# Where the attention layers of a five-layer graph network wait for their next rows, and where their Q products and Q copies stand

### Which function is being tuned?

```python
def attention_masked(x, adj):            # first layer, 12 heads of 32
    q, k, v = heads(x @ Wq + bq), heads(x @ Wk + bk), heads(x @ Wv + bv)
    s = q @ k.T / sqrt(32) + beta * adj
    return softmax(where(adj > 0, s, -9e15)) @ v

def attention_biased(x, adj):            # fourth layer
    q, k, v = heads(x @ Wq.T), heads(x @ Wk.T), heads(x @ Wv.T + bv)
    s = q @ k.T / sqrt(384) + 2 * adj    # rows with only zeros are taken out
    return (softmax(s) @ v) @ Wo.T + bo

def convolution(h, adj):                 # layers 2, 3 and 5
    d = softmax(h @ h.T / sqrt(384)) * adj
    a = d / (d.sum(-1) + 1e-10)
    c = upper(a) @ (h @ Wl.T + bl) + diag(a) * (h @ Ws.T + bs) + lower(a) @ (h @ Wr.T + br)
    return relu(layernorm(c) * gain + shift)

x = layernorm(x + attention_masked(x, adj))
x = layernorm(x + convolution(convolution(x, adj), adj))
x = layernorm(x + attention_biased(x, adj))
x = layernorm(x + convolution(x, adj))
```

### What was edited?

Three things change, and no arithmetic. In the second attention TensorE waits for the next rows just ahead of the Q products, behind the weighting, the first scores and the mixing, instead of at the start of the step. In the first attention six of the nine matmuls of the first Q block stand ahead of the weighting, and the last three go behind the mixing. On ScalarE, in the first attention, the copies of Q's first half come after one group of exponentials instead of two, and those of its second half after two; in the second attention the order of ScalarE's work is the same as before.

```diff
-                    for n, (a, b, c) in enumerate(steps):
+                    for n, (a, b, c) in list(enumerate(steps))[part[0]:part[1]]:
...
-                def opening_qk(s, weight, in_psum, frees, first=False, blocks=range(C)):
-                    for m in blocks:
+                def opening_qk(s, weight, in_psum, frees, first=False, parts=((0, 3 * C),) * C):
+                    for m, part in enumerate(parts):
+                        if part[0] == part[1]:
+                            continue
                         half, n = m // 2, m % 2
-                        if n == 0:
+                        if n == 0 and part[0] == 0:
...
                     ahead = opening and main and ph["masked"]
-                    if opening:
+                    whole, none, some = (0, 3 * C), (0, 0), 6
+                    if ahead:
                         pe.wait_ge(xT_hi_ready, i + 2 + P0)
                         pe.wait_ge(xT_lo_ready, i + 2 + P0)
-                    if ahead:
-                        opening_qk(o, 0, q_in_psum, q_free, start, (0,))
+                        opening_qk(o, 0, q_in_psum, q_free, start, ((0, some), none, none))
...
-                    if opening:
-                        opening_qk(o, 0, q_in_psum, q_free, start, (1, 2) if ahead else range(C))
+                    if ahead:
+                        opening_qk(o, 0, q_in_psum, q_free, start, ((some, 3 * C), whole, whole))
+                    elif opening:
+                        pe.wait_ge(xT_hi_ready, i + 2 + P0)
+                        pe.wait_ge(xT_lo_ready, i + 2 + P0)
+                        opening_qk(o, 0, q_in_psum, q_free, start)
...
                     if main:
-                        exps(I, 0, (0, 1))
+                        exps(I, 0, (0,))
                     if ph["masked"]:
                         if opening:
-                            opening_q(J, o, (0, 1))
+                            opening_q(J, o, (0,))
+                        if main:
+                            exps(I, 0, (1,))
+                        if opening:
+                            opening_q(J, o, (1,))
                         if main:
                             exps(I, 0, (2, 3))
                             exps(I, 1, (0, 1))
                     else:
                         if main:
-                            exps(I, 0, (2,))
+                            exps(I, 0, (1, 2))
```

More of the change, by code:

```diff
@@ L407, in await_weight, with wide @@
                     pe.wait_ge(w_lo_ready, blocks_before(ph["p"]) + C * n + c + 1)
-                def wide(dst, s, weight, m, first=False):
+                def wide(dst, s, weight, m, first=False, part=(0, 3 * C)):
                     xT = {"hi": xT_hi[s], "lo": xT_lo[s]}
                     steps = [(a, b, c) for c in range(C) for a, b in (("hi", "hi"), ("hi", "lo"), ("lo", "hi"))]
-                    for n, (a, b, c) in enumerate(steps):
+                    for n, (a, b, c) in list(enumerate(steps))[part[0]:part[1]]:
                         if first and (a, b) == ("hi", "hi"):
@@ L418, in wide @@
                     return last
-                def opening_qk(s, weight, in_psum, frees, first=False, blocks=range(C)):
-                    for m in blocks:
+                def opening_qk(s, weight, in_psum, frees, first=False, parts=((0, 3 * C),) * C):
+                    for m, part in enumerate(parts):
+                        if part[0] == part[1]:
+                            continue
                         half, n = m // 2, m % 2
-                        if n == 0:
+                        if n == 0 and part[0] == 0:
                             for free, count in frees[half]:
                                 hold(pe, free, count)
-                        last = wide(PROJ_BANKS[half][:, n * G2:(n + 1) * G2], s, weight, m, first and m == 0)
+                        last = wide(PROJ_BANKS[half][:, n * G2:(n + 1) * G2], s, weight, m, first and m == 0, part)
                         if m != 0:
```

### What does the profiler show before the change?

One profiled execution on the slowest core, in us unless ns is written; L12 is line 12 of the kernel. 1 busy time (PEld: TensorE's weight loads), 2 busy tenths in 40 slices (PEclk: granted clock), 3 DMA queues, 4 the chain that ended last, 5 costly groups with the idle time before them and its releaser, 6 DMA issues. The chain is left out here.

```text
span 2657.4 us, 72016 instructions
## 1 busy us (share of the span) xinstructions
PE 2493.9 (94%) x20544; PEld 2335.1 (88%) x20544; DVE 2296.5 (86%) x8795; ACT 1669.8 (63%) x5713; POOL 814.1 (31%) x1516
## 2 busy tenths in 40 slices
PE   7999999989999999999999888888888888999998
PEld 6888888879999999999999877877888888999998
DVE  5998888879998889999998777777777778999998
ACT  5888888874444445555555665666666665555555
POOL 1111111111111112443333444434444443333333
PEclk9999999999999999999999988989999999999999
DMA  5233322324333334434444322122221222444442
GB/s 133 70 80 80 76 74 69 80 71 106 70 69 69 69 69 124 98 96 99 96 98 110 81 60 57 43 60 59 58 54 48 59 60 71 100 99 99 99 99 78
DMA packets 636298, 211.71 MB, mean 80 GB/s; under 512 B 513008, under 2 KB 636144, under 8 KB 636144
## 3 DMA queue, kind: packets, MB, share of 16 engines
q1 hardware_dynamic: 636144, 210.19, 32.7%
HBM read 147.20 MB, written 62.91 MB: 79 GB/s over the span
## 5 line engine op out<-in xcount | busy, mean ns | idle before, releaser
L761 ACT ACTIVATE prob<-score,neg_max 128x128 f32<-128x128 f32 x1536 | 596.1, 395 | 131.9 <-DVE neg_max L1039 131.9
L613 PE MATMUL bank<-w_hi,xT_hi 128*128 128x384 f32 x1728 | 597.9, 346 | 0.0
L613 PE MATMUL bank<-w_hi,xT_lo 128*128 128x384 f32 x1728 | 581.4, 336 | 0.0
L613 PE MATMUL bank<-w_lo,xT_hi 128*128 128x384 f32 x1728 | 581.2, 336 | 0.0
L416 PE MATMUL bank<-xT_hi,w_hi 128*128 128x256 f32 x1152 | 336.6, 292 | 27.3 <-ACT w_hi L682 15.6
L613 PEld LDWEIGHTS bank<-w_lo,xT_hi 128*128 128x128 f32 x1728 | 325.2, 188 | 0.0
L613 PEld LDWEIGHTS bank<-w_hi,xT_hi 128*128 128x128 f32 x1728 | 324.8, 188 | 0.0
L416 PE MATMUL bank<-xT_lo,w_hi 128*128 128x256 f32 x1152 | 324.7, 282 | 0.0
L416 PE MATMUL bank<-xT_hi,w_lo 128*128 128x256 f32 x1152 | 324.4, 282 | 0.0
L613 PEld LDWEIGHTS bank<-w_hi,xT_lo 128*128 128x128 f32 x1728 | 324.3, 188 | 0.0
L761 ACT ACTIVATION_READ_ACCUMULATOR prob<-score,neg_max 128x1 f32 x1536 | 297.3, 194 | 0.0
(11 more groups left out here) (125 smaller groups left out, 6445.1 us busy)
## 6 DMA issues: line engine op xcount, KB each, us to landing
between<-y_out SPq DMA_DIRECT2D x256, 192.0 KB, 1.9
x_in<-between SPq DMA_DIRECT2D x512, 96.0 KB, 3.0
x_res<-between SPq DMA_DIRECT2D x96, 384.0 KB, 3.4
adj_in<-in_adj SPq DMA_DIRECT2D x160, 128.0 KB, 3.1
x_in<-in_x SPq DMA_DIRECT2D x128, 96.0 KB, 3.3
x_res<-in_x SPq DMA_DIRECT2D x32, 384.0 KB, 3.4
out_dram<-y_out SPq DMA_DIRECT2D x64, 192.0 KB, 1.9
w_raw<-in_L_gnn_Wk SPq DMA_DIRECT2D x2, 576.0 KB, 6.1
```

Source lines behind the costliest of these rows:

```text
L613: last = nc.tensor.matmul(dst, xT[a][:, c, g * N:(g + 1) * N], w[b][:, weight, c, :], start=x == 0, stop=x == len(steps) - 1)
L761: last = nc.scalar.activation(prob[g][:, r, m, :], score[g][:, r, m, :], ACT.Exp, bias=neg_max[g][:, hd:hd + 1], scale=-1.0, accum_out=p_s ...
```

### How fast was the old version?

| | |
|---|---|
| median of 3 executions | 2657.42 us (2654.7 to 2659.15) |
| the profiled execution | 2659.3 us, span 2657.4 us |
| TensorE busy | 2493.9 us (94%) |
| VectorE / ScalarE / GpSimd busy | 2296.5 (86%) / 1669.8 (63%) / 814.1 us (31%) |
| 1580 to 2170 us (second attention for the most part) | TensorE 512.79, VectorE 445.00, ScalarE 382.02, GpSimd 250.81 us busy of 590; granted TensorE clock 0.93 |
| 0 to 443 us (first attention) | TensorE 411.12, VectorE 369.40, ScalarE 355.18 us busy of 443; granted clock 1.00 |

### What happened to the run time?

The edit saved 5.1% of the run time.

| | before | after |
|---|---|---|
| median | 2657.45 us (2654.7 to 2659.15, 4 runs) | 2521.01 us (2519.03 to 2523.04, 4 runs) |
| ratio after / before | | 0.9488, 95% interval 0.9471 to 0.9504 |
| span of the profiled execution | 2657.4 us | 2521.2 us |
| from the first row transpose of one layer to that of the next: first attention | 556.8 us | 538.9 us |
| the same: layers 2 and 3 (convolutions) | 441.9, 432.2 us | 441.9, 432.3 us |

So the second attention gave 118.1 us and the first 17.9 us, together 136.0 of the 136.4 us; the convolutions stayed where they were. The rows of the table are distances between VectorE's row transposes (the writes of hT) in the two timelines, 160 of them, 32 for each layer.

A forecast was written before the change was run, and what follows sets the result against it. The prediction took TensorE to set the pace in both attentions, its main idle time being one wait in the second. It summed 2657.4 - 93 (second attention) - 8 (first) = 2556 us, range 2522 to 2592 us.

The forecast's parts named there:

- which wait, and that it would go: Second attention, step start: TensorE idles 90.3 us over some 30 steps for low rows; moved, Q products should not wait.
- the clock: Second attention's mixing: nine matmuls start over 2.72 us against 1.51 us before the wait; most of 1.2 us returns.
- what a step gives back: Second attention: 2.6 to 3.8 us leave each step, less new short waits; 3.0 us over 31 steps, 93 us.
- the limit: Second attention's step held by VectorE and ScalarE, first attention losing 0.35 us a step: about 2668 us; slower, chance 0.02.
- the first attention: Earlier Q copies and first scores 0.35 us earlier, exponentials later by a copy: 0.25 us a step, 8 us.
- the wait of the K products for the copies of Q: First attention: 0.5 us a step, 11.7 us in 23 steps; the earlier first copy removes most of it.

### Why the time fell further than forecast

**What was measured and what caused it.** The time fell from 2657.45 to 2521.01 us. In each step TensorE weights the values of the previous graph, makes the first scores, mixes the heads, and then makes Q, K and V of the next pair from its rows, which stand in a high and a low part. The main cause is that TensorE no longer stands still at the start of each step of the second attention for rows that none of the work before the Q products needs: with this wait moved alone the kernel took 2539.13 us, 118.0 of the 136.4 us. About 33 us of this is the slow clock that followed the idle time: with the wait left in place but filled with 20 matmuls of no use, the kernel took 2624.3 us, 32.8 us less than before. The rest, about 85 us, is by difference the idle time itself, and the traces bear it out: a late step had 2.7 us less of it and an early one 2.9 us, which is some 87 us over 31 steps.

**Right: which wait, and that it would go.** The prediction took the wait of the weighting for the low part of the next rows, 90.3 us in all, for idle time on the engine that sets the pace, and expected the low rows to land before the Q products want them. After the change the low rows land at 1730.92 us in one step, while the first Q product starts at 1732.32 us, and no wait for them is left on TensorE.

**Right in kind, partly by luck in size: the clock.** It expected that the mixing, whose nine matmuls started over 2.72 us behind the idle time and over 1.51 us elsewhere, would win back 1.2 us. It now takes 1.52 us, and the granted clock rose from 0.93 to 0.99 over the second attention. But 2.72 us was one of the longest: the nine matmuls behind the wait started over 2.1 us in the mean of 30 steps, so the mixing by itself gave some 0.6 us a step. In other steps the slow stretch struck the weighting and the scores. The run that filled the wait showed a clock of 1.00 and 32.8 us in all, 1.1 us a step; that this comes near the 1.2 us is chance. Where the granted clock was 0.50 (1.2 GHz) the matmuls of 384 columns started 0.32 us apart, where it was 1.00 (2.4 GHz) 0.17 to 0.18 us. The Trainium skill, page "TensorE: Matmul & The Clock Gate", section "Back-to-back issue gap", gives the columns over 1.2 GHz for the slow level, which makes an estimated 0.320 us here and which the trace bears out, and for a matmul by itself at the fast one the columns over 2.4 GHz and 2.5 ns, an estimated 0.1625 us, a little under what these matmuls show.

**Wrong: what a step gives back.** The prediction worked out 2.6 to 3.8 us a step and then took 3.0, 93 us in all, as VectorE, ScalarE and GpSimd were to turn part of it into new waits. This is the step that failed: the stage gave 118.1 us over 31 steps, 3.8 us each. What came back was small: in late steps a wait of 0.36 us at the mixing, for its low operand. VectorE, 17.9 us busy in a step of 20.1 us on average, did not become the limit. Most of its idle time before had been waiting for TensorE: of 57 us idle in 240 us, 31.3 us for ScalarE's rounding of the values that TensorE weighted late, and 18.1 us for the scores. With ten more matmuls (1.18 us) in each step of the new kernel the late steps grew by 1.15 us, so TensorE still set the pace there.

**Missed: the steps are of two kinds.** The sum was read from one late step. In the early steps of the stage, when the next layer's weights are prepared as well, the wait was 3.9 us instead of 3.0 us and the clock lower (0.90 against 0.94): that preparation stands ahead of the row transpose on VectorE and put it 1.2 us later. They went from 24.94 to 20.51 us, 4.4 us, against 23.3 to 19.61 us, 3.7 us, for the late ones. Only in these steps did the other engines take more than 0.4 us back, 1.3 us a step at the mixing; the ten added matmuls cost them 0.26 us. So the mean of 3.8 us a step meets the upper end of the prediction's 2.6 to 3.8 us only because early steps above it and late steps below it even out. This is also why the wait pays best when it moves behind the mixing: with it between the first scores and the mixing the kernel took 2542.32 us, 21.3 us more.

**Wrong in size: the first attention.** The forecast was 0.25 us a step, 8 us; it gave 17.9 us, from 17.48 to 16.97 us in a typical step. The prediction counted the wait of the K products for the copies of Q at 0.5 us a step, which was the idle time of the weight loads; the matmuls themselves waited 0.3 us. It put no figure on the second scores' wait for VectorE, which was as long, 0.3 us a step. With the first scores alone made earlier (six of the nine matmuls of the first Q block ahead of the weighting) the latter wait went and the kernel took 7.2 us less; with the earlier copies alone the former went, for 5.6 us. Together they gave 18.1 us, about 5 us more than the two apart. The intervals of the two single runs (each some 3 us to either side) leave much of this open; the steps show 0.25 and 0.16 us alone and 0.51 us together, which is 3 us over 31 steps. In earlier steps of the stage the copies alone gave nothing, as a wait for the attention's copy (0.3 us a step) took the place of the one removed; with both parts it shrank to 0.2 us.

**The range** of 2522 to 2592 us ended 1 us above the time. Of the 35 us between forecast and time, 25 are the second attention (118 against 93 us), cut down for waits that no row of the kernel before showed, and 10 the first (18 against 8 us).

### What carries over to other kernels?

A wait at the head of a step should stand just ahead of the first instruction that needs it; whatever stands between is a free filling. When an engine is the busiest and yet waits once a step, price the removal at the full idle time, add the slow clock behind it where the matmul distances show one, averaged over many steps, and cut the sum only for a wait that can be named. Look at steps of each kind, those that also prepare the next layer's weights too, before one is multiplied by their number.

### What did the runs show of the hardware?

Useless work on TensorE paid for itself: 20 matmuls a step, over some 30 steps, made the kernel 32.8 us faster with the wait still in place. Idle stretches of about 2.8 us a step (late) and 3.9 us (early) went with a granted clock of 0.94 and 0.90, and with matmuls at half speed in the weighting, the scores or the mixing behind them; which of these they struck changed from step to step. With 2.0 us idle in early steps (the wait between scores and mixing) the clock was 0.97; with 1.3 us in the kernel after, and some 1.5 us in the kernel with the filled wait, it was 1.00.
